# Which engine converts the counts while GpSimd scatters: ScalarE alone instead of VectorE and ScalarE in turns

### Which function is being tuned?

```python
row = jnp.concatenate([edge_index[0], loops])
col = jnp.concatenate([edge_index[1], loops])
deg = jax.ops.segment_sum(jnp.ones_like(col, dtype=x.dtype), col, num_segments=n)
deg_inv_sqrt = jnp.where(deg > 0, jax.lax.rsqrt(jnp.maximum(deg, 1e-12)), 0.0).astype(x.dtype)
edge_weight = deg_inv_sqrt[row] * deg_inv_sqrt[col]
h = x
for _ in range(K):                      # K = 2
    msgs = edge_weight[:, None] * h[col]
    h = jax.ops.segment_sum(msgs, row, num_segments=n)
out = h @ W.T + b
```

### What does the change do?

In the first four segments of the first hop ScalarE converts all four places of the ring and VectorE none; the last segment and the second hop keep the split.

```diff
@@ -486,6 +486,10 @@
+        def own_half(h, seg):
+
+            return h > 0 or seg == NS
+
@@ -780,7 +784,7 @@                       (ScalarE, convert_counts)
                 r0, r1 = SEGS[h][seg]
                 n0 = loads_before(h, seg, ig)
                 with e.Fori(0, (r1 - r0) // RING) as n:
-                    for a in (1, 3):
+                    for a in (1, 3) if own_half(h, seg) else range(RING):
                         e.wait_ge(s_a[a], (n + (n0 + 1)) * 16)
                         e.wait_ge(s_afree[a], n + (n0 + 1))
                         nc.scalar.activation(ring[:, a, :, :], raw[:, a, :, :], ACT.Copy).then_inc(s_conv[a], 1)
@@ -1197,7 +1201,8 @@                     (VectorE, add_sums)
                 n = len(hop_bank) * rounds_before(h, 0, 0)
                 for seg in range(len(SEGS[h])):
                     for ig in range(IG):
-                        convert_counts(h, seg, ig)
+                        if own_half(h, seg):
+                            convert_counts(h, seg, ig)
                         for j, o in enumerate(hop_bank):
```

### What does the profiler show before the change?

One profiled execution on the slowest core, in us unless ns is written; L12 is line 12 of the kernel. 1 busy time (PEld: TensorE's weight loads), 2 busy tenths in 40 slices (PEclk: granted clock), 3 DMA queues, 4 the chain that ended last, 5 costly groups with the idle time before them and its releaser, 6 DMA issues.

```text
span 10861.1 us, 163408 instructions
## 1 busy us (share of the span) xinstructions
PE 5651.3 (52%) x57426; PEld 4757.7 (44%) x57427; DVE 3790.6 (35%) x7667; ACT 3084.8 (28%) x3921; POOL 6910.7 (64%) x6540
## 2 busy tenths in 40 slices
PE   4466655555555556666600000009508468199995
PEld 3355544444444444545500000009507466199993
DVE  1455543434444344444450000004204234244442
ACT  1233322222222222222200000006305234066660
POOL 1477777777777777777787777778777774400000
PEclk9976666666666666666655555559758677599995
DMA  7555411111111111111110000005304233266650
GB/s 246 207 201 183 131 32 34 32 34 32 34 32 32 34 32 34 32 34 32 31 30 10 12 0 0 0 20 170 94 0 142 75 109 109 64 186 185 184 172 12
DMA packets 638397, 823.10 MB, mean 76 GB/s; under 512 B 275756, under 2 KB 501320, under 8 KB 637776
## 3 DMA queue, kind: packets, MB, share of 16 engines
q1 hardware_dynamic: 402720, 696.54, 20.3%
q0 software_dynamic: 208736, 115.45, 6.0%
q10 hardware_dynamic: 26826, 9.90, 0.4%
HBM read 596.07 MB, written 225.22 MB: 76 GB/s over the span
## 4 chain that ended last, share of the span: by engine, by line
POOL 62%; issue 19%; PE 14%; DVE 2%; DMA 1%; SPq 1%; ACT 1%; DVEq 0%; POOLq 0%; ACTq 0%
POOL counts L665 31%; POOL arena L651 29%; PE bank L930 9%; POOL arena L682 2%; PE sums L930 1%; PE bank L956 1%; PE bank L841 1%; PE bank L957 1%; PE bank L834 1%; PE bank L842 1%; DMA digits<-H 0%; DVE added L1206 0%; SPq L503 0%; PE bank L950 0%; ACT hidden_v L721 0%
## 5 line engine op out<-in xcount | busy, mean ns | idle before, releaser
L651 POOL DMA_INDIRECT arena<-node_rows,idx x3125 | 3241.7, 1037 | 1259.6 <-issue 951.5
L665 POOL DMA_INDIRECT counts<-weight,cell x3125 | 3399.1, 1088 | 952.5 <-issue 952.5
L930 PE MATMUL bank<-arena 128*128 x20832 | 2089.1, 252 | 1914.2 <-DVE arena L1194 1913.6
L930 PEld LDWEIGHTS bank<-arena 128*128 128x128 bf16 x20832 | 1813.3, 101 | 1942.6 <-issue 1932.0
L786 ACT ACTIVATE arena<-arena 128x1792 bf16<-128x1792 uint8 x868 | 1472.6, 1697 | 3515.9 <-DMA arena<-counts 2812.1
L1194 DVE CAST arena<-arena 128x1792 bf16<-128x1792 uint8 x868 | 951.5, 1100 | 3511.7 <-DMA arena<-counts 2550.5
L448 PE MATMUL sums<-H,OH 128*128 128x64 bf16 (+1 forms) x20550 | 891.0, 217 | 834.9 <-DVE OH L416 834.7
L1117 DVE TENSOR_TENSOR arena<-bank,arena 128x256 f32<-128x256 f32 x875 | 346.1, 396 | 2615.6 <-DMA arena<-node_rows,idx 2590.8
L448 PEld LDWEIGHTS sums<-H,OH 128*128 128x128 bf16 x20550 | 873.3, 114 | 860.6 <-DVE OH L416 859.7
L378 ACT ACTIVATE H<-arena 128x256 bf16<-128x256 f32 x875 | 344.4, 394 | 2072.8 <-DVE arena L1117 2071.7
L885 PE MATMUL bank<-b2e,ones_b 3*128 3x256 bf16 x875 | 265.9, 304 | 882.6 <-DVE arena L1117 817.9
(11 more groups left out here) (181 smaller groups left out, 4904.9 us busy)
## 6 DMA issues: line engine op xcount, KB each, us to landing
arena<-counts SPq DMA_DIRECT2D x1736, 224.0 KB
counts<-X SPq DMA_DIRECT2D x124, 1568.0 KB
arena<-in_edge_attr SPq DMA_DIRECT2D x125, 448.0 KB, 3.3
arena<-node_rows,idx POOLq DMA_INDIRECT x3125, 2.4
counts<-weight,cell POOLq DMA_INDIRECT x3125
hop_parts<-arena ACTq DMA_DIRECT2D x2, 4704.0 KB, 20.0
digits<-H SPq DMA_DIRECT2D x12, 781.2 KB
X<-digits SPq DMA_DIRECT2D x250, 37.5 KB
```

Of the source, the lines that this page charges most:

```text
L651: e.indirect_dma_start(out=rows[:, q, k, :], out_offset=None, in_=node_rows, in_offset=bass.IndirectOffsetOnAxis(ap=idx[:, q, k:k + 1], ax ...
L665: e.indirect_dma_start(out=put_to, out_offset=bass.IndirectOffsetOnAxis(ap=cell[:, t:t + 1], axis=0), in_=weight[:, t:t + 1], in_offset=No ...
L930: mm = nc.tensor.matmul(o, ring[:, a, b, :], moving, start=False, stop=False)
```

### How fast was the old version?

| what | us |
|---|---|
| time, median of three runs (10,863.83 to 10,874.37) | 10,864.19 |
| profiled execution: time / span in the profile | 10,862.88 / 10,861.1 |
| GpSimd's scatter at L665: 3,125 x 1,088 ns | 3,399.1 |
| ScalarE's conversions at L786: 868 x 1,697 ns | 1,472.6 |
| VectorE's conversions at L1194: 868 x 1,100 ns | 951.5 |
| first conversion | 7,305.2 |
| TensorE at work on segment 0 (336 conversions), about | 7,305 to 7,765 |
| on segment 1 (224), about | 8,180 to 8,503 |
| on segment 2 (140), about | 8,644 to 8,890 |
| on segment 3 (84), about | 8,905 to 9,100 |
| on the last segment (84) | 9,110 to 9,277 |
| second hop (868), from its gather to its last bank | 9,500 to 10,575 |

### What was predicted before the run?

GpSimd's scatters were taken to bound the kernel between 7,305 and 9,105 us. 10,864 - 176 + 10 gave about 10,698 us, and somewhat more for slower rounds made 10,703 us, range 10,682 to 10,765 us.

### Faster or slower?

The edit saved 1.6% of the run time.

The kernel takes 10,691.07 us, the median of eight runs (10,685.17 to 10,699.59), against 10,866.51 us for the one before in the same comparison: a ratio of 0.9837 with a 95% interval of 0.9827 to 0.9848, some 175 us less. The profiled execution took 10,693.62 us with a span of 10,691.6 us, 169.5 us less than the span before.

The account below looks back on a forecast made before the run.

Parts of the forecast that it names:

- The price of a cast: GpSimd's scatters, 7,305 to 9,105 us: each of 392 VectorE conversions costs them 0.45 us, 176 us given back.
- Which engine was to blame: Scatters in the four segments: VectorE holds them up, 1.28 us under a CAST against 0.96 us under an ACTIVATE.
- ScalarE's slower pace: Four segments: ScalarE alone takes 1.78 us a block against 1.4 us; segment 0 takes 600 us instead of 460.
- The 10 us: End of segment 3: about 8,935 us, behind the scatter's end at 8,929 us; 10 us off the gain.
- the hand-over: From the last scatter to the last segment, which starts when scatters land: 10 us lost as segment 3 ends later.
- for slower rounds: Added to the sum: somewhat more time for slower rounds, from about 10,698 to 10,703 us.
- The way to no gain: TensorE in the four segments: clock 0.5, 2.3 us a block, segment 3 ends near 9,125, time 10,885 us; chance slower 0.03.

### Why was the prediction right?

**The main cause.** The kernel became 175 us faster because 392 VectorE casts no longer hold up GpSimd, whose scatters of counts set the time between 7,305 and 9,105 us. A scatter takes 0.97 us undisturbed; one that began under a cast took 1.24 to 2.14 us, and the mean from 7,300 us on was 1.111 us, now 0.970. Three runs show it. With the casts added to the changed kernel again, their results unused, it took 10,894.3 us. With VectorE keeping its half of the work, but by a TENSOR_REDUCE of 2.02 us instead of a CAST of 1.09 us, it took 10,690.1 us, the whole gain with no work moved to ScalarE. With a TENSOR_TENSOR of 2.03 us it took 11,124.4 us. So moving the work was one way to the gain, not the cause of it.

**The price of a cast.** The prediction divided the scatters that a window of 100 us lost, 13, by the 37 casts in it: 0.45 us for each, 176 us in all. (13 scatters at the 1.26 us that it used are 16.4 us and not its 16.7, so 0.44 us and 174 us.) In the kernel before the scatters' busy time in the whole stretch exceeds 0.970 us each by 179.7 us, 0.46 us a cast; the last scatter starts 178.9 us earlier. The size was right to 3 us. As a constant it was less right: with half the casts left a cast cost 0.55 us, and with casts added beside the changed kernel, their results unused, 0.54 us. The price hangs on where a cast begins: within the first 0.51 us of a scatter it held that scatter until 0.12 us after its own end, at a cost of 0.28 to 0.75 us; one that began later held the next scatter, 0.84 us beyond its own end, at 0.55 us in the mean. The 0.45 us was read from the kernel before with its own pattern of starts, and holds for that pattern.

**Which engine was to blame.** It was read off the timeline: the scatter under a CAST was long, the one under an ACTIVATE was not. This held, with 62 conversions of ScalarE in 100 us beside 79 scatters of 0.97 us.

**ScalarE's slower pace.** The first hop's rows are worked through in five segments, and each may start only when the scatter has passed its rows. The prediction put 1.78 us on a block, so that segment 0 would take 600 us, and took 10 us off the gain because segment 3, the last that runs beside the scatter, would end behind it. Conversions follow each other faster than that, 16 in 25.48 us or 1.59 us each: the engine's 1.70 us for one alone is not its pace in a row. Segment 0 took about 560 us, which cost nothing, since idle time followed it. Segments 2 and 3 took 416 us where the prediction had 415, and ended at 8,934.8 us where it had 8,935. Segment 2 took 248 us of these and segment 3 161 us, with 7 us between them in which ScalarE waited for segment 3's first loads. The chain that ended last leaves the scatters there, 159 us before the last of them, and goes on with segment 3:

```profile
8766.86 2.13 DMA counts<-weight,cell
8769.39 2.82 DMA arena<-counts
8772.23 1.71 ACT arena L790
8774.09 2.10 PE bank L934 x12
```

The 10 us were right for nearly the reason given: segment 3's end lay 8.6 us behind the start of the last scatter, where it had been 15 us ahead of it, and VectorE's last reductions ended only at 8,940.8, so that the last segment's first product came 169.4 us earlier, 9.5 us less than the last scatter. That is the whole gain of the profiled span, 169.5 us. The prediction had 161 us: 176, less 10 for the hand-over, less 5 "for slower rounds"; the 5 were not needed, since the last segment kept its 165 us, and the scatter gained 3 more. That the total came out within 12 us of the measured median thus rests on terms that were each nearly right, not on errors that cancelled. The medians differ by 175 us; the 6 us between that and the profiled executions lie in the spread of the runs.

**The way to no gain.** A thinner TensorE was to fall to a granted clock of 0.5 and double a block's 1.16 us. It did not: from 7,500 to 7,600 us the granted clock was 0.97, so nearly all at the upper level of 2.4 GHz, with TensorE 85% busy, against 0.94 with 96% before; 0.5 (1.2 GHz) is what the windows show where TensorE does nothing. Over segments 2 and 3 (8,519 to 8,935 us) it was 0.87, and there the blocks of some 2 us stand at the starts of rounds, as in the kernel before. In segment 0 TensorE waited 0.26 us before a block and its products kept ScalarE's pace of one in 1.59 us.

**What the prediction did not know.** It said "VectorE's conversion", without asking what in it does the harm. The first guess behind it, that only an instruction as fast as the cast (1.09 us for a block) does, was wrong by 434 us for the TENSOR_TENSOR of 2.03 us. The runs say this of three forms: the CAST (one input, 1.09 us) and the TENSOR_TENSOR (two inputs, 2.03 us) hold the scatter, the TENSOR_REDUCE (one input, 2.02 us) does not. That the first two share a second stream of reading is an inference; another slow instruction with one input was not run. The Trainium skill, SBUF — State Buffer, section "Who interferes with whom", states a rule of this kind: VectorE and GpSimd share a pair of SBUF ports; a VectorE instruction in a two-port mode takes it for its whole duration, one with two SBUF inputs contends with a GpSimd instruction that reads SBUF, and tensor_reduce on this chip never contends. These runs agree in which forms hold the scatter: one that began under a CAST took 1.24 to 2.14 us, all but 2 of the 392 that began under a TENSOR_TENSOR 1.62 to 2.82 us, and the 583 that began under a TENSOR_REDUCE 0.97 us. That the ports are the place, and that the CAST runs in a two-port mode, no run here shows.

### What carries over to other kernels?

Where GpSimd issues scatters or gathers on the critical path, divide the scatters lost in a window by VectorE's instructions in it, by form, before moving work to another engine: the form can cost more than the work. A slower VectorE instruction can make the faster kernel there if VectorE has the idle time for it: here the TENSOR_REDUCE of 2.02 us gave the same time as moving the work. Take the price of one instruction as a mean over where it happens to begin, here 0.46 to 0.55 us, and not as a constant. When an engine takes over work beside the path, check where it hands over at the path's end: here 9.5 of 178.9 us were lost again, in one round of products and reductions.

### What did the runs show of the hardware that was not expected?

- A scatter that starts under a cast and a scatter in which a cast starts are held for different times. In the kernel before, the scatter begun at 7,604.64, just ahead of its cast, ended 0.12 us after the cast's end (7,605.92 and 7,605.80); one begun at 7,607.50 under a cast that ended at 7,608.39 ended at 7,609.24, 0.85 us after it, nearly a whole scatter later. Over the whole stretch the medians are 0.12 and 0.84 us. The Trainium skill, SBUF — State Buffer, section "A bandwidth-pool intuition that's wrong", gives about 115 ns behind the end of the VectorE instruction for a DMA held up so; the first of the two agrees, the second is outside it. The second pair:

```profile
7607.30 1.09 DVE L1194 CAST arena<-arena 128x1792 bf16<-128x1792 uint8 x1 [1.50 <-DMA arena<-counts]
...
7607.50 1.74 POOL L665 DMA_INDIRECT counts<-weight,cell  x1 [0.30 <-issue]
```

- There is a sharp point in the scatter, 0.51 us after its start, behind which a cast no longer holds it. In the kernel before, casts begun up to 0.511 us into a scatter all lengthened it (the last of them to 1.72 us). With one begun at 0.513 us the scatter took 0.97 us, and the cast was held, 1.35 us instead of 1.09; the next scatter then began under the cast and was held in turn:

```profile
7478.93 1.35 DVE L1194 CAST arena<-arena 128x1792 bf16<-128x1792 uint8 x1 [0.94 <-DMA arena<-counts]
7479.69 1.42 POOL L665 DMA_INDIRECT counts<-weight,cell  x1 [0.30 <-issue]
```

- The TENSOR_TENSOR shows the second kind alone: scatters begun under it end 0.84 us after its end in the median, and the 34 that were running clear of one when another TENSOR_TENSOR began took at most 1.08 us. The Trainium skill, SBUF — State Buffer, section "Who interferes with whom", reports a probe in which tensor_tensor did not stall a DMA issued by GpSimd. For this scatter, whose offsets and data lie in SBUF, the runs have it lose 1.13 us for each TENSOR_TENSOR, and the measurement decides.
- A TENSOR_REDUCE over an axis of one element works as a conversion from bytes to bf16: 2.02 us for 128 x 1,792, against 1.09 us for the CAST, 2.03 us for the TENSOR_TENSOR and 1.70 us for ScalarE's ACTIVATE.
